# Normalisations moved to the head of the block that uses them, chunk by chunk, and expert units worked on in pairs

**Trace summary.** One profiled execution on the slowest core, in us unless ns is written; L12 is line 12 of the kernel. 1 busy time (PEld: TensorE's weight loads), 2 busy tenths in 40 slices (PEclk: granted clock), 3 DMA queues, 4 the chain that ended last, 5 costly groups with the idle time before them and its releaser, 6 DMA issues. The chain is left out here.

```text
span 2831.5 us, 37161 instructions
## 1 busy us (share of the span) xinstructions
PE 2410.7 (85%) x12115; PEld 849.0 (30%) x12115; DVE 2368.6 (84%) x2441; ACT 1500.2 (53%) x2800; POOL 1942.2 (69%) x1479
## 2 busy tenths in 40 slices
PE   6888888888888888888888888977889897899898
PEld 2222222222222222222222222311563534532522
DVE  6999999999999999999999999999445556722556
ACT  4445454444454444555555456644565565655565
POOL 5999999999999999999999999999110002100000
PEclk8999999999999999999999999999999999999999
DMA  4222222232322222223222222331100005400000
GB/s 154 80 88 78 86 80 89 76 89 77 87 85 80 85 80 85 77 82 115 83 90 82 81 65 77 86 90 50 74 1 1 1 1 140 117 1 1 1 1 12
DMA packets 100170, 192.75 MB, mean 68 GB/s; under 512 B 16528, under 2 KB 49552, under 8 KB 99344
## 3 DMA queue, kind: packets, MB, share of 16 engines
q1 hardware_dynamic: 99984, 190.46, 22.5%
HBM read 159.13 MB, written 15.14 MB: 62 GB/s over the span
## 5 line engine op out<-in xcount | busy, mean ns | idle before, releaser
L636 POOL TENSOR_TENSOR ssm_weighed<-ssm_state,ssm_c_rep 128x750 f32<-128x750 f32 (+2 forms) x960 | 1358.7, 1433 | 82.3 <-DVE ssm_state L583 79.0
L531 ACT ACTIVATE work<-work,a_neg 128x750 f32<-128x750 f32 (+3 forms) x960 | 784.4, 818 | 685.9 <-PE work L335 679.3
L335 PE MATMUL work<-ssm_stack,ssm_weights 96*128 96x512 bf16 (+3 forms) x2867 | 717.5, 333 | 322.3 <-DVE ssm_state L583 306.1
L583 DVE TENSOR_TENSOR_SCAN ssm_state<-work,ssm_dbx 128x750 f32<-128x750 f32 (+2 forms) x576 | 902.9, 1594 | 11.5 <-ACT work L531 6.0
L385 PE MATMUL ysum<-ssm_weighed,ssm_weights 128*64 128x375 f32 (+1 forms) x3584 | 798.2, 524 | 0.0
L583 DVE TENSOR_TENSOR_SCAN ssm_state<-work,ssm_pool_dbx 128x750 f32<-128x750 f32 (+2 forms) x384 | 615.8, 1604 | 4.9 <-ACT work L533 4.0
L626 POOL TENSOR_TENSOR ssm_pool_dbx<-ssm_rows_in,ssm_b_rep 128x750 f32<-128x750 f32 (+2 forms) x384 | 547.1, 1425 | 28.5 <-DMA ssm_rows_in<-dx_rows 28.3
L566 DVE TENSOR_TENSOR ssm_dbx<-work,ssm_b_rep 128x750 f32<-128x750 f32 (+2 forms) x576 | 496.4, 862 | 18.4 <-PE work L335 18.1
L335 PEld LDWEIGHTS work<-ssm_stack,ssm_weights 96*128 96x128 bf16 x2867 | 182.5, 98 | 1081.5 <-DVE ssm_state L583 688.7
L385 PEld LDWEIGHTS ysum<-ssm_weighed,ssm_weights 128*64 128x64 f32 x3584 | 180.5, 137 | 284.2 <-issue 255.4
L484 ACT ACTIVATE ssm_part<-ysum 128x375 bf16<-128x375 f32 (+1 forms) x136 | 65.6, 483 | 123.0 <-PE ysum L329 123.0
(11 more groups left out here) (476 smaller groups left out, 2506.5 us busy)
## 6 DMA issues: line engine op xcount, KB each, us to landing
ssm_rows_in<-dx_rows SPq DMA_DIRECT2D x614, 187.5 KB, 3.3
ssm_stack<-ssm_part SPq DMA_DIRECT2D x144, 93.8 KB, 3.0
ssm_rows_in<-dx_rows SPq DMA_DIRECT2D x52, 187.0 KB, 3.3
ssm_rows_in<-dx_rows SPq DMA_DIRECT2D x102, 93.5 KB, 2.7
skewL<-atL2pad SPq DMA_DIRECT2D x16, 282.0 KB, 3.0
dx_rows<-ssm_delta_x SPq DMA_DIRECT2D x12, 375.0 KB, 2.5
atL2sh<-skewL SPq DMA_DIRECT2D x16, 280.5 KB, 3.6
skewL<-atL2pad SPq DMA_DIRECT2D x16, 267.3 KB
```

The source lines that it names most:

```text
L335: mm = pe.matmul(work[:, start + a:start + b], selector[:, 128 * (k % 16):128 * (k % 16) + 128], stack[gr.i % 2][k // 16][:, 2 * h + t, a: ...
L531: op = act.activation(later, later, ACT.Exp, scale=a_neg[:, PAIRS * gr.layer + k:PAIRS * gr.layer + k + 1])
L583: dve.tensor_tensor_scan(state[u % RING][:, 0:gr.width], work[:, at:at + gr.width], source[:, 0:gr.width], 0.0, ALU.mult, ALU.add).then_in ...
L636: pool.tensor_tensor(weighed[u % PAST][:, 0:gr.width], state[u % RING][:, 0:gr.width], repeated(c_rep, gr, h), ALU.mult).then_inc(weighed_ ...
```

**Timings so far.**

| part of the execution | span, us | share |
|---|---|---|
| state-space part | up to about 1992 | 70% |
| four layers and closing normalisation | about 840 | 30% |
| whole profiled execution | 2831.5 (its own time 2833.43) | |
| PE busy | 2410.7 | 85% |
| DVE busy | 2368.6 | 84% |
| ACT busy | 1500.2 | 53% |
| POOL busy | 1942.2 | 69% |

**Reference program.**

```python
def _layernorm(x, axis=-1, eps=1e-05):
    m = jnp.mean(x, axis=axis, keepdims=True)
    v = jnp.var(x, axis=axis, keepdims=True)
    return (x - m) / jnp.sqrt(v + eps)

h = ssm(x)
h = h + L0_attn(_layernorm(h), ...)   # 4 heads, output projection
h = h + L0_ffn(_layernorm(h), ...)    # own norm with gamma, beta; top 2 of 8 experts, gelu
h = h + L1_attn(_layernorm(h), ...)   # 1 head
h = h + L1_ffn(_layernorm(h), ...)    # top 2 of 8, relu
h = h + L2_attn(_layernorm(h), ...)   # own norm with gamma, beta; 4 heads, relative positions
h = h + L2_ffn(_layernorm(h), ...)    # shared block and top 2 of 8, two blocks each, gelu
h = h + L3_attn(_layernorm(h), ...)   # 1 head
h = h + L3_ffn(_layernorm(h), ...)    # top 2 of 16, relu; then a closing norm with gamma, beta
```

**Modification.** The separate normalisation blocks and the set-up blocks of the attention are gone. A class `Normed` holds the normalisation as three engine programs, which now run at the start of the attention's block and of the experts' block; its PSUM banks are those that the block uses later for other things. Ln, Exp and the write of `xn` go chunk by chunk, and consumers wait for the chunk they need. The table loads written at the head of each normalisation and all `keep_busy` matmuls there and in the set-up are gone; the two gelu blocks load the Ln/Exp table at their end. In the experts two units go together: `down`, `down`, `spread`, `up`, `up`, `spread`. The closing normalisation stores four chunks with four DMAs instead of two.

```diff
+class Normed:
...
+    def on_tensor(self, pe):
+        for c in range(CHUNKS + 1):
+            if c < CHUNKS:
+                pe.matmul(self.centred[c], self.w("centre"), self.src[:, columns(c)], start=True,
+                          stop=True).then_inc(self.centred_ready, 1)
+            if c:
+                pe.wait_ge(self.squared, c)
+                pe.matmul(self.var[c - 1], self.w("mean"), self.squares[c - 1][:, :], start=True,
+                          stop=True).then_inc(self.var_ready, 1)
+
+    def on_scalar(self, act):
+        def square(c):
+            act.wait_ge(self.centred_ready, c + 1)
+            act.activation(self.squares[c][:, :], self.centred[c], ACT.Square).then_inc(self.squared, 1)
+
+        square(0)
+        square(1)
+        act.wait_ge(self.eps_ready, 1)
+        for c in range(CHUNKS):
+            act.wait_ge(self.var_ready, c + 1)
+            act.activation(self.rstd[c][:, :], self.var[c], ACT.Ln, bias=self.eps[:, 0:1], scale=self.one_more).then_inc(self.logged, 1)
+            act.wait_ge(self.logged, c + 1)
+            act.activation(self.rstd[c][:, :], self.rstd[c][:, :], ACT.Exp, scale=-0.5).then_inc(self.rstd_ready, 1)
+            if c + 2 < CHUNKS:
+                square(c + 2)
+
+    def on_vector(self, dve):
...
+            if self.scale_shift is None:
+                dve.tensor_tensor(self.dst[:, columns(c)], self.centred[c], self.rstd[c][:, :], ALU.mult).then_inc(self.written, 1)
+                continue
...
 class Post:
...
-    def norm(self, src, dst, again=None, closing=None, loaded=None):
...
-                    if not closing:
-                        pe.wait_ge(log_ready, 1)
-                        keep_busy(pe, 6 if again else 4, var[:, 0, 0:CHUNK], self.w("centre"), src[:, cols(0)])
...
-                    act.preload_act_table_set(LOG_AND_EXP)
...
-    def attention(self, L, xn):
+    def attention(self, L, xn, scale_shift=None):
...
-                        keep_busy(pe, 2, S[0][:, 0, 0:CHUNK], self.w("centre"), xn[:, 0:CHUNK])
...
+            def begin_tensor(pe):
+                if pos:
+                    pe.matmul(S[0][:, 1, 0:TOK], self.w(L + "wpos"), self.w(L + "pe"), start=True, stop=True).then_inc(pos_proj, 1)
+                    pe.wait_ge(pos_proj, 2)
+                norm.on_tensor(pe)
+                if pos:
+                    pe.wait_ge(prepared, PREPARED)
...
+                            pool.wait_ge(norm.written, b // 2 + 1 if at.i is None else CHUNKS)
                             pool.tensor_copy(xb[ring(b, p)][:, :], xn[:, ds(b * TOK, TOK)]).then_inc(x_copied, 1)
...
+                            if at.i is None and u < 2:
+                                pe.wait_ge(norm.logged, CHUNKS if pos else 2 * u + 2)
...
+                    begin_scalar(act)
                     run(act, step)
...
-    def ffn(self, L, xn, parts_T, dst, base):
+    def ffn(self, L, xn, parts_T, src, dst, base, scale_shift=None, loaded=None):
...
+                    norm.on_tensor(pe)
+                    pe.wait_ge(*self.ffn_loaded[L])
                     for t in range(GTILES):
+                        needed = (TILE_AT[t] + GT - 1) // CHUNK + 1
+                        pe.wait_ge(norm.written, needed)
...
+                    pe.wait_ge(norm.logged, CHUNKS)
                     for u in range(turn_at):
                         up(u)
...
-                    for u in range(len(units)):
-                        c, e, n = units[u]
+                    for u in range(0, len(units), 2):
                         if u % NB == shared:
-                            add_biases(c)
+                            add_biases(units[u][0])
                         down(u)
-                        if e is not None and turn[u] % per == per - 1 and turn[u] // per + 2 < len(WIDE) * E:
-                            spread(turn[u] // per + 2)
-                        if u + ring + 1 < len(units):
-                            up(u + ring + 1)
+                        down(u + 1)
+                        spreads = [turn[k] // per + 2 for k in (u, u + 1) if k in turn and turn[k] % per == per - 1
+                                   and turn[k] // per + 2 < len(WIDE) * E]
+                        for s in spreads[0:1]:
+                            spread(s)
+                        for k in (u + ring + 1, u + ring + 2):
+                            if k < len(units):
+                                up(k)
+                        for s in spreads[1:2]:
+                            spread(s)
...
+                    if func == ACT.Gelu:
+                        act.preload_act_table_set(LOG_AND_EXP)
```

More of the change, by code:

```diff
@@ L741, with columns, __init__ @@
 LATE = ("L1", "attention", "L2", "L3")
+def columns(c):
+    return slice(c * CHUNK, (c + 1) * CHUNK)
+class Normed:
+    def __init__(self, post, ctx, sem, tag, src, dst, centred, var, scale_shift=None, add_to=None):
+        sb = lambda name, n: ctx.enter_context(post.nc.sbuf_tensor(f"{tag}_{name}", [128, n], F32))
+        self.w, self.src, self.dst, self.centred, self.var = post.w, src, dst, centred, var
+        self.scale_shift, self.add_to = scale_shift, add_to
+        again = scale_shift and add_to is None
+        self.one_more, self.bias = (1.0 + EPS, EPS * EPS) if again else (1.0, EPS)
+        self.squares = [sb(f"squares{c}", CHUNK) for c in range(CHUNKS)]
+        self.rstd = [sb(f"rstd{c}", CHUNK) for c in range(CHUNKS)]
+        self.eps = sb("eps", 1)
+        self.centred_ready, self.squared, self.var_ready, self.logged, self.rstd_ready, self.eps_ready, self.scaled, self.written = (
+            sem("norm_" + n) for n in ("centred", "squared", "var", "logged", "rstd", "eps", "scaled", "written"))
+    def on_tensor(self, pe):
[22 more added lines that the diff above has]
+    def on_vector(self, dve):
+        dve.memset(self.eps[:, :], self.bias).then_inc(self.eps_ready, 1)
+        for c in range(CHUNKS):
+            dve.wait_ge(self.rstd_ready, c + 1)
+            if self.scale_shift is None:
+                dve.tensor_tensor(self.dst[:, columns(c)], self.centred[c], self.rstd[c][:, :], ALU.mult).then_inc(self.written, 1)
+                continue
+            gamma, beta = (self.w(n) for n in self.scale_shift)
+            target = self.dst[:, columns(c)] if self.add_to is None else self.rstd[c][:, :]
+            dve.scalar_tensor_tensor(target, self.centred[c], gamma, self.rstd[c][:, :], ALU.mult, ALU.mult).then_inc(self.scaled, 1)
+            dve.wait_ge(self.scaled, c + 1)
+            if self.add_to is None:
+                dve.tensor_scalar(target, target, beta, None, ALU.add).then_inc(self.written, 1)
+            else:
+                dve.scalar_tensor_tensor(self.add_to[:, columns(c)], target, beta, self.add_to[:, columns(c)], ALU.add,
+                                         ALU.add).then_inc(self.written, 1)
@@ L759, in sems, with closing @@
         return self.phases.open(f"p{self.phase}{kind}")
-    def norm(self, src, dst, again=None, closing=None, loaded=None):
+    def closing(self, src, gamma, beta, hidden, out):
         with ExitStack() as ctx:
             sem = self.sems("norm")
[L766 to L777, removed]
+            ps = ctx.enter_context(self.nc.psum_tensor("last_norm", [128, 2 * CHUNKS, PIECE], F32))
+            norm = Normed(self, ctx, sem, "last", src, None, [ps[:, c, 0:CHUNK] for c in range(CHUNKS)],
+                          [ps[:, CHUNKS + c, 0:CHUNK] for c in range(CHUNKS)], (gamma, beta), hidden)
+            out_done = sem("out")
+            with self.nc.Block() as block:
                 self.phases.clear_before(block)
@@ L792, in _ @@
                 @block.scalar
                 def _(act):
-                    act.preload_act_table_set(LOG_AND_EXP)
[L795 to L804, removed]
+                    norm.on_scalar(act)
@@ L806, in _ @@
                 @block.vector
                 def _(dve):
-                    dve.memset(eps[:, :], bias).then_inc(eps_ready, 1)
+                    norm.on_vector(dve)
+                @block.sync
+                def _(sp):
                     for c in range(CHUNKS):
[L810 to L839, removed]
@@ L842, in attention @@
-    def attention(self, L, xn):
+                        sp.wait_ge(norm.written, c + 1)
+                        sp.dma_start(out[:, columns(c)], hidden[:, columns(c)]).then_inc(out_done, 16)
+                    sp.wait_ge(out_done, 16 * CHUNKS)
+    def attention(self, L, xn, scale_shift=None):
         a = ATTN[L]
@@ L881, in attention @@
             V = M
+            var_at = [(1, 0), (1, 1), (0, 0), (0, 1)] if pos else [(0, 0), (0, 1), (1, 0), (1, 1)]
+            norm = Normed(self, ctx, sem, tag, hidden, xn,
+                          [M[:, 0:CHUNK], O_bank[:, 0:CHUNK], T[:, 0, 0:CHUNK], T[:, 1, 0:CHUNK]],
+                          [S[k][:, j, 0:CHUNK] for k, j in var_at], scale_shift)
             set_up, prepared, pos_proj = sem("set_up"), sem("prepared"), sem("pos_proj")
```

(84 more changed lines are left out.)

**Estimate beforehand.** Only 840 us after the untouched selective-scan part change, bounded at block heads by a latency chain, afterwards ScalarE's activations. Gains of 18, 12, 2.5 and net 7 were summed as 39 us, less 2 for colder TensorE: 2799 us, range 2785 to 2816.

**Outcome.** The edit saved 1.5% of the run time.

The median fell from 2836.51 us (4 runs, 2834.97 to 2839.18) to 2791.99 us (4 runs, 2789.34 to 2802.09): 44.5 us, ratio 0.9848 with a 95% interval of 0.9829 to 0.9868. 2799 us had been forecast, 2785 to 2816 as the range.

A forecast was written before the change was run, and what follows sets the result against it.

The forecast's parts named there:

- Heads of the attention: Start of four attention blocks: 12.0 us from table load to first q activation becomes 7.5; four at 4.5 give 18 us.
- Heads of the experts: Start of four experts' blocks: squares to end of logits falls from 11.7 us to about 8.5; four give 12 us.
- Closing: The last normalisation of the kernel loses its table load and half of its grouping: 2.5 us gained.
- The table load as a full link of the chain: At a normalisation's start, the load's 1.28 us was counted in the serial chain before the first q activation.
- Pairs: Experts' matmuls: 49 pairs save 0.36 us each, 17 us; 17 pairs without up-projections lose about 0.6 each, 10; net 7.
- Clock: TensorE runs colder without the filler matmuls: 2 us lost.
- The rival, the lower clock through the attentions of L1 and L3: Without fillers the clock drops in every head and stays low there, some 25 us each: about 2850 us; slower: chance 0.04.

**Why the prediction was right.**

The main cause of the 44.5 us is the latency at the heads of the blocks that use a normalisation, from a block's start to its consumer's first work. With the normalisations moved and the experts' units left one by one the kernel took 2804.4 us, 29 less than the kernel before on the same chip (ratio 0.988); with the units in pairs alone it took 2822.7 us, 11 less (0.9954).

Within the heads two things were changed at once, the place of the normalisation and its chain. The same chunk-by-chunk normalisation put back into blocks of its own took 2820.0 us, 28 more than the changed kernel, and 22 more when filler matmuls kept TensorE busy up to the border. That is the place. The chain itself, chunk by chunk and without table loads, gave 9 us, not clear of the noise: those blocks with fillers took 2813.9 us, the old blocks with the same pairs 2822.7. Measured in one profiled execution of each kernel by the stages of the four layers alone ("by stages" from here on, without the state-space part and its spread), place and chain weigh about the same, 15.5 and 16.5 us. So which of them is the larger stays open.

The forecast added up heads of the attention, heads of the experts, the closing normalisation and the pairs, less a loss for the clock, to 37.5 us; 44.5 were measured (43.7 by stages). The mechanism held; the sizes were off in both directions.

- **Heads of the attention, forecast 18 us: 19.1 by stages.** The estimate of 7.5 us from the head's start to the first q activation, by ScalarE's twelve activations, met 7.3.
- **Heads of the experts, forecast 12 us (four times 3.2 is nearer 13): about 10.** The logits end 9.1 us into the block, not 8.5; with the heads moved alone the four experts' stages lost 9.4 us.
- **Closing, forecast 2.5 us: 2.3.**
- **The table load as a full link of the chain: wrong, but without weight in the sum.** Put back at all nine heads, it left the kernel at 2792.2 us, within the spread of the changed kernel. In L3's experts the first square then came 1.26 us after the first centring matmul, and 0.90 without the load, because it waits for that matmul anyway: 0.36 us of 1.28. The Trainium skill (ScalarE: Activation LUTs, "What ACT_TABLE_LOAD costs") gives 1283 ns for the load and about 1380 ns of drain besides, for every switch to a different set. The trace agrees on 1.28 us for the load; a drain behind it does not show. In the kernel before, the head behind L0's gelu experts is such a switch, and the first square starts 0.02 us after the load ends (2197.04):

```profile
2195.76 1.28 ACT L794 ACT_TABLE_LOAD   x1 [5.10 <-PEq L1351]
2197.06 2.02 ACT L797 ACTIVATE n5squares<-n5centred 128x374 f32<-128x374 f32 x4
```

- **Pairs, forecast 17 less 10, net 7: about 10 by stages and 11 by medians with the pairs alone.** A full pair went from 4.69 to 4.32 us, 0.37 for 0.36 expected, 49 times. The tail was mis-sized, the last units of an experts' block, where no up-projections are left and two `spread` matmuls (each lays an expert's routing weight over the partitions) meet: the forecast set its pairs against TensorE's pace of 1.30 us a unit, but VectorE's 1.39 us a unit set it before, so a pair lost 0.4 and not 0.6. With the tail one by one again the kernel took 2786.4 us, 5.6 less than the changed kernel (7.3 by stages). The Trainium skill (TensorEngine Tiling, "Key Properties") says that changing the tiling mode drains TensorE. The trace is in line with it: the up-projection works on halves of the rows, the down-projection on halves of the columns, and leaving out two of the six changes between them and the spread saved 0.37 us, about 0.2 each. That it is a drain, and not a weight load that no longer hides, no run shows.
- **Clock, forecast 2 us lost.** No run isolates this term. By stages TensorE spent about 60 us at its lower level (0.50) before and 66 after; by that the loss is 3 us at most, as an estimate, if TensorE had set the pace throughout. L1's and L3's attention show a granted clock of 0.93 and 0.90, against 0.97 and 0.94 before, and are shorter all the same.
- **The rival, the lower clock through the attentions of L1 and L3, 25 us each.** In the changed kernel it did not come: 0.90 over the 50.0 us of L3's attention is some 10 us at the lower level. It exists, but smaller and rarer: one profiled execution with the heads moved alone spent 60.0 us in L1's attention instead of 48.8, with the granted clock at 0.50 for about 37 us. Why that one and not the others stays open.

Some 3 us by stages remain that no term explains: the experts' stages lost 22.3 us in the changed kernel, and 9.4 and about 10 with either half alone.

How the 28 us of the place split is open too. Three filler matmuls at the end of each separate normalisation brought the kernel from 2820.0 to 2813.9 us (11.5 us by stages). In L1's experts that was TensorE no longer running at the lower level behind the border; for the whole kernel the intervals overlap, so the share of the clock in the 28 us is not shown. The rest is waiting at the border and for the whole normalisation.

**What to carry to other kernels.**

A small stage between two large ones is paid in latency: start it inside the block that consumes it, let each consumer wait for its own chunk, and count the chain of the one engine that is left (here ScalarE's twelve activations). Group matmuls of one shape, but only while what must stand between them is not a hand-over with another engine: here the pairs gained 0.37 us each in mid-loop and lost 0.4 in the tail, where two spreads met and the second had to wait until ScalarE had copied the first. Take the pace to beat from the engine that sets it in that stretch, not from the one being reordered.

**What the runs showed of the hardware that was not expected.**

- An idle of 2.21 us at a border was followed by about 9 us at a granted clock of 0.50 to 0.55 in L1's experts (logits 5.27 us). With 2.05 us of fillers ahead of the border the granted clock was 1.00 and the logits took 2.82. The Trainium skill (TensorE: Matmul & The Clock Gate, "What's actually happening") says that the throttled state is the default and activity releases it. These two runs agree in direction; the next point does not.
- The lower level can last: about 37 us (2196 to 2233) in one L1 attention of the kernel with the heads moved alone, with TensorE shown busy throughout from 2198 on. The same attention code in the changed kernel showed 0.93 over its stage.
- The state-space part, the same code in every kernel, began its last write anywhere from 1984.2 to 1998.9 us in eight profiled executions. Effects of a few us in the rest of the kernel had to be read by stages.
